# A macaron layer on 8 cores: attention in turns of two slots, with a ratio of softmax sums

## What was changed

- The loops of the attention go over 32 turns of two slots. TensorE computes the two scores of the next turn one after the other, then weighs V, then transposes the two slots of the turn before, one into psT and one into psY, then fills.
- For all pairs but the last, the first exponentials stay unscaled. The second ones are multiplied by `ratio` = -lam x sum1 / sum2 and added. The factor 1/sum1 is put on later: the reciprocals go to DRAM with one transfer for each head (4 bytes an element) and come back as rows broadcast over 64 partitions (`o_scale`), and VectorE multiplies the weighed V by them (`raw_o`), from PSUM to SBUF. The high and low parts of the output are taken from there, and kept for each pair in the room of used weights.
- GpSimd scales and adds six of eight slots (one scaling and one addition a slot instead of up to two and one). VectorE mixes two of eight, with one instruction and no scaling ahead of it. The last eight slots are scaled as before, on GpSimd, and mixed on VectorE.
- ScalarE makes all copies of transposed tiles.
- The fills of V go to psO (two of them ahead of the loop), those of queries and keys to psM. The projections move to psM, after the last fill: three of the eight pairs in turns 28 to 30, the others behind the loop.

```diff
-    E1, E2 = 5, 4
+    E1, E2 = 6, 4
...
+    o_raw, o_scale = m.sb("o_raw", [P, S]), m.sb("o_scale", [P, S])
+    scale_rows = nc.dram_tensor("scale_rows", (PAIRS, 2, S), F32, kind="Internal").ap()
+
+    o_hi, o_lo = ([w[:, 2 * g:2 * g + 2].rearrange("p h c -> p (h c)") for g in range(PAIRS)] for w in (wqk_hi, wqk_lo))
...
+    psH, psL = [psM[:, 0:HS], psO[:, 0:HS]], [psY[:, 0:HS], psO[:, 0:HS]]
+    psR = [psY[:, 0:HS], psA[0][:, 0, 0:HS]]
...
+    TURNS = SLOTS // 2
+
+    M_AT = {}
+    for h in range(2, H):
+        M_AT[2 * h - 5], M_AT[2 * h - 4] = ("k", h), ("q", h)
+
+    V_EARLY = [(("v", 0), psY), (("v", 1), psT)]
+    V_AT = {n: ("v", n + 2) for n in range(2 * J - 2)}
+    M_HEADS = FIRST + [M_AT[t] for t in sorted(M_AT)]
+    M_ORDER = FIRST + [use for use, _ in V_EARLY]
+    for t in range(-1, TURNS):
+        M_ORDER += [at[t] for at in (M_AT, V_AT) if t in at]
...
-    MIX, MIX_V, TURN, COPY, M_READ = 1, 3, 4, 5, 1
-
-
-    WEIGH = [(13, 13), (15, 13), (17, 14), (19, 14)]
-    O_HIGH, O_LOW, O_PROJECT = (20, 15), (21, 16), (22, 17)
+    TURN, COPY = 1, 2
+
+
+    WEIGH = [(6, 6), (7, 6), (8, 7), (9, 7)]
+
+    O_RAW, O_HIGH, O_LOW = 10, 11, 12
+    PROJECT = {28: (0,), 29: (1,), 30: (2,)}
...
+        return psT[:] if i % 2 == 0 else psY[:].rearrange("p (k q) -> p k q", q=P)
+
+    MIXED_V = (1,5)
+    COPIED_V = ()
...
+    def whole(i):
+
+        return i >= 2 * QT * LAST
+
+    def mixed_by_vector(i):
+        return whole(i) or i % 8 in MIXED_V
+
+    def scaled_by_pool(i):
+        return whole(i) or not mixed_by_vector(i)
...
+        for g in range(LAST):
+            slots = slice(2 * QT * g, 2 * QT * (g + 1))
+            sp.wait_ge(ratio_done, QT * (g + 1))
+            with nc.allow_non_contiguous_dma("one value for each row of a score tile"):
+                for n in range(2):
+                    sp.dma_start(scale_rows[g, n].rearrange("(t p) -> p t", p=P),
+                                 recips[:, 2 * QT * g + QT * n:2 * QT * g + QT * (n + 1), 0]).then_inc(rows_out, DMA)
+            sp.wait_ge(rows_out, 2 * DMA * (g + 1))
+            wait(sp, o_raw_done, g)
+            for n in range(2):
+                sp.dma_start(o_scale[n * D:(n + 1) * D], scale_rows[g, n].rearrange("(a q) -> a q", a=1).to_broadcast([D, S])).then_inc(rows_in, DMA)
...
+            if not scaled_by_pool(i):
+                return
+            if whole(i):
+                pool.wait_ge(recip_done, i // 2 + 1)
+                nc.gpsimd.tensor_scalar(e2[:, i % E2], e2[:, i % E2], recips[:, i, 1:2], minus_lam[:], ALU.mult, ALU.mult).then_inc(e2_scaled, 1)
+            else:
+                pool.wait_ge(ratio_done, i // 2 + 1)
+                nc.gpsimd.tensor_scalar(e2[:, i % E2], e2[:, i % E2], ratio[:, i % E1:i % E1 + 1], 1.0, ALU.mult, ALU.mult).then_inc(e2_scaled, 1)
+                pool.wait_ge(e2_scaled, count(scaled_by_pool, i))
                 nc.gpsimd.tensor_tensor(e1[:, i % E1], e1[:, i % E1], e2[:, i % E2], ALU.add).then_inc(probs_pool, 1)
...
-        def reciprocals(i):
-            dve.wait_ge(exp_done, 2 * i + 2)
-            nc.vector.reciprocal(recips[:, i % E1], sums[:, i % E1]).then_inc(recip_done, 1)
-            if scaled_by_vector(i):
-                dve.wait_ge(recip_done, i + 1)
-                nc.vector.tensor_scalar(e2[:, i % E2], e2[:, i % E2], recips[:, i % E1, 1:2], minus_lam[:],
-                                        ALU.mult, ALU.mult).then_inc(e2_dve, 1)
+        def reciprocals(t):
+            two, ring = slice(2 * t, 2 * t + 2), slice(2 * t % E1, 2 * t % E1 + 2)
+            dve.wait_ge(exp_done, 4 * t + 4)
+            nc.vector.reciprocal(recips[:, two], sums[:, ring]).then_inc(recip_done, 1)
+            if not whole(2 * t):
+                dve.wait_ge(recip_done, t + 1)
+                nc.vector.scalar_tensor_tensor(ratio[:, ring], sums[:, ring, 0], minus_lam[:], recips[:, two, 1],
+                                               ALU.mult, ALU.mult).then_inc(ratio_done, 1)
 
         def mix(i):
-            dve.wait_ge(*e2_scaled(i))
-            nc.vector.scalar_tensor_tensor(e1[:, i % E1], e1[:, i % E1], recips[:, i % E1, 0:1], e2[:, i % E2],
-                                           ALU.mult, ALU.add).then_inc(probs_dve, 1)
+            if whole(i):
+                dve.wait_ge(e2_scaled, count(scaled_by_pool, i))
+                nc.vector.scalar_tensor_tensor(e1[:, i % E1], e1[:, i % E1], recips[:, i, 0:1], e2[:, i % E2],
+                                               ALU.mult, ALU.add).then_inc(probs_dve, 1)
+            else:
+                dve.wait_ge(ratio_done, i // 2 + 1)
+                nc.vector.scalar_tensor_tensor(e1[:, i % E1], e2[:, i % E2], ratio[:, i % E1:i % E1 + 1], e1[:, i % E1],
+                                               ALU.mult, ALU.add).then_inc(probs_dve, 1)
...
+        def raw_o(g):
+            dve.wait_ge(rows_in, 2 * DMA * (g + 1))
+            dve.wait_ge(pv_done, g + 1)
+            wait(dve, o_lo_done, g)
+            nc.vector.tensor_tensor(o_raw[:], psO[:], o_scale[:], ALU.mult).then_inc(o_raw_done, 1)
+
         def low_o(g):
             dve.wait_ge(o_hi_done, g + 1)
-            nc.vector.scalar_tensor_tensor(o_lo[:], psO[:], bv_s[:, g:g + 1], f32(o_hi[:]), ALU.add, ALU.subtract).then_inc(o_lo_done, 1)
+            nc.vector.scalar_tensor_tensor(o_lo[g], o_raw[:], bv_s[:, g:g + 1], f32(o_hi[g]), ALU.add, ALU.subtract).then_inc(o_lo_done, 1)
...
-            for i in range(DVE_STEPS):
-                if i < SLOTS:
-                    maximum(i)
-                if i == 0:
-                    low_m(FIRST[-1], FIRST_BANK[-1])
-                if (past := slot_due(i, MIX)) is not None:
-                    reciprocals(past)
-                past = SLOTS - 1 if i == SLOTS else slot_due(i, MIX_V)
-                if past is not None and mixed_by_vector(past) and (past < SLOTS - 1 or i == SLOTS):
-                    mix(past)
-                if (g := pair_due(i, O_LOW)) is not None:
+            for t in range(TURNS):
+                if t > 0:
+                    reciprocals(t - 1)
+                if t < TURNS:
+                    maximum(2 * t)
+                    if t == 0:
+                        low_m(FIRST[-1], FIRST_BANK[-1])
+                if t - 2 in M_AT:
+                    low_m(M_AT[t - 2])
+                if t < TURNS:
+                    maximum(2 * t + 1)
+                if t == 0:
+                    for use, bank in V_EARLY:
+                        if on_vector(use):
+                            copy_v(use, bank)
+                if t - 1 in V_AT and on_vector(V_AT[t - 1]):
+                    copy_v(V_AT[t - 1])
+                if (g := pair_due(t, O_RAW)) is not None:
+                    raw_o(g)
+                if t > 0:
+                    for past in (2 * t - 2, 2 * t - 1):
+                        if mixed_by_vector(past):
+                            mix(past)
+                for past in (2 * t - 2 * COPY, 2 * t - 2 * COPY + 1):
+                    if past >= 0 and copied_by_vector(past):
+                        copy_p(past)
+                if (g := pair_due(t, O_LOW)) is not None:
                     low_o(g)
...
+            for t in range(TURNS):
+                if t == COPY:
                     act.wait_ge(a_lo_done, len(A_PIECES))
-                for past in copied_at(i):
-                    if not copied_by_vector(past):
+                if t < TURNS:
+                    exps(2 * t)
+                    exps(2 * t + 1)
+                if t == 0:
+                    for use, bank in V_EARLY:
+                        if not on_vector(use):
+                            copy_v(use, bank)
+                if t - 1 in M_AT:
+                    high_m(M_AT[t - 1])
+                for past in (2 * t - 2 * COPY, 2 * t - 2 * COPY + 1):
+                    if past >= 0 and not copied_by_vector(past):
                         copy_p(past)
-                if i - M_READ in M_AT:
-                    use = M_AT[i - M_READ]
-                    if use[0] != "v":
-                        high_m(use)
-                    elif not on_vector(use):
-                        copy_v(use)
-                if i < SLOTS:
-                    exps(i)
-                if (g := pair_due(i, O_HIGH)) is not None:
+                if t - 1 in V_AT and not on_vector(V_AT[t - 1]):
+                    copy_v(V_AT[t - 1])
+                if (g := pair_due(t, O_HIGH)) is not None:
                     high_o(g)
-                if (half := half_due(i, LAST_O_HIGH)) is not None:
-                    act.wait_ge(wo_done, LAST)
-                    act.wait_ge(pv_done, LAST + half + 1)
-                    nc.scalar.activation(o_hi[:, cols[half]], psH[half], ACT.Identity, bias=bv_s[:, LAST:LAST + 1]).then_inc(o_hi_done, 1)
-                if (half := half_due(i, LAST_Y)) is not None:
-                    act.wait_ge(wo_done, LAST + half + 1)
```

(144 more changed lines are left out.)

78 lines of the change are left out of this document (26 added, 52 removed).

## The program it belongs to

```python
x = x + 0.5 * ffn(layernorm(x))
z = layernorm(x)
A1, A2 = Q1 @ K1.T * s, Q2 @ K2.T * s            # 16 heads, 512 x 512 each, d = 64
P = softmax(A1) - lam * softmax(A2)
O = P @ V                                        # 64 columns a head
Y = concat_heads(O) @ Wo + bo
x = x + layernorm(Y) * gamma_beta * (1 - 0.8)
x = x + 0.5 * ffn(layernorm(x))
```

## Where the time went without the edit

| what | value |
|---|---|
| median of 3 runs | 335.29 us (335.28 to 335.52) |
| profiled execution, its time | 335.48 us |
| span of its slowest core (all cores 332.0 to 333.3) | 333.3 us |
| granted clock of TensorE, mean of that core | 0.998 |
| TensorE (PE) busy, whole span | 319.3 us (96%) |
| VectorE (DVE) busy | 262.1 us (79%) |
| ScalarE (ACT) busy | 259.1 us (78%) |
| GpSimd (POOL) busy | 218.8 us (66%) |
| PE, DVE, ACT, POOL busy in 185 to 195 us, inside the attention | 10.00, 8.66, 8.96, 8.65 us of 10 |
| chain that ended last, share of the span | PE 82%, DVE 11%, ACT 3% |

### Its profile

How to read it: one execution, slowest core, us unless ns; L and a number is a source line. 1 busy time by engine, 2 the same in 40 slices (tenths; PEclk the granted TensorE clock), 3 DMA queues, 4 the chain that set the end, 5 groups by cost and what they waited for, 6 DMA issues and landing times.

```text
span 333.3 us, 5208 instructions; the slowest of 8 cores (332.0 to 333.3 us)
## 1 busy us (share of the span) xinstructions
PE 319.3 (96%) x1652; PEld 216.0 (65%) x1652; DVE 262.1 (79%) x496; ACT 259.1 (78%) x566; POOL 218.8 (66%) x203
## 2 busy tenths in 40 slices
PE   8999999999898999999999999999898999999996
PEld 8688788887455554555554555554467788888884
DVE  3876789886889898899988888988896676666663
ACT  2878888884689987999989899898854377777762
POOL 2535677993199796999998898879952135555510
PEclk9999999999999999999999999999999999999999
DMA  6486756430000030000300000000000003332000
GB/s 158 154 219 126 213 141 156 115 94 3 0 2 2 0 94 3 0 0 2 84 15 0 0 2 1 3 0 0 2 0 4 0 0 84 104 95 96 3 0 31
DMA packets 21532, 16.73 MB, mean 50 GB/s; under 512 B 3289, under 2 KB 17410, under 8 KB 21506
## 3 DMA queue, kind: packets, MB, share of 16 engines
q1 hardware_dynamic: 21506, 16.41, 18.5%
HBM read 16.14 MB, written 0.26 MB: 49 GB/s over the span
## 4 chain that ended last, share of the span: by engine, by line
PE 82%; DVE 11%; ACT 3%; POOL 1%; issue 1%; DVEq 0%; POOLq 0%; ACTq 0%
PE psA L896 13%; PE psA L35 9%; PE psO L922 8%; PE psA L36 8%; PE psA L39 8%; PE psT L913 8%; PE psY L35 5%; PE psY L39 5%; PE psY L36 5%; DVE neg_max L550 3%; PE psM L35 3%; PE psT L803 2%; DVE e L557 2%; PE psM L39 2%; PE psM L36 2%; DVE k_lo L540 1%
## 5 line engine op out<-in xcount | busy, mean ns | idle before, releaser
L550 DVE TENSOR_REDUCE neg_max<-psA 128x1 f32<-128x512 f32 x128 | 82.0, 682 | 10.5 <-PE psA L896 10.0
L739 ACT ACTIVATE e<-psA,neg_max 128x512 f32<-128x512 f32 x128 | 87.2, 695 | 3.1 <-DVE neg_max L550 2.5
L512 DVE TENSOR_TENSOR e<-psA,e 128x512 f32<-128x512 f32 x64 | 44.2, 691 | 36.1 <-ACT e L695 26.4
L430 POOL TENSOR_TENSOR e<-e 128x512 f32<-128x512 f32 x48 | 63.2, 1316 | 5.6
L695 ACT ACTIVATE e<-psA 128x512 f32<-128x512 f32 x64 | 38.3, 599 | 24.6 <-PE psA L39 22.7
L424 POOL TENSOR_SCALAR e<-e,recips 128x512 f32<-128x512 f32 x48 | 42.2, 879 | 18.6 <-DVE recips L554 18.5
L746 ACT ACTIVATE room<-psT 128x512 f32<-128x512 f32 x60 | 36.6, 610 | 9.2 <-PE psT L913 9.0
L402 POOL TENSOR_TENSOR wd_lo<-raw_d,wd_hi 128x512 fp32r<-128x512 f32 x15 | 20.9, 1394 | 31.9 <-ACT wd_hi L680 31.9
L913 PE MATMUL psT<-ident,e 128*128 128x128 f32 x240 | 39.3, 286 | 0.1
L913 PEld LDWEIGHTS psT<-ident,e 128*128 128x128 f32 x240 | 25.2, 140 | 21.9 <-issue 20.1
L402 POOL TENSOR_TENSOR wg_lo<-raw_g,wg_hi 128x512 fp32r<-128x512 f32 x15 | 21.9, 1460 | 20.7 <-ACT wg_hi L680 20.7
(11 more groups left out here) (178 smaller groups left out, 724.1 us busy)
## 6 DMA issues: line engine op xcount, KB each, us to landing
raw_g<-in_L_ffn_Wg_dram SPq DMA_DIRECT2D x16, 256.0 KB, 3.1
raw_u<-in_L_ffn_Wu_dram SPq DMA_DIRECT2D x16, 256.0 KB, 3.7
raw_d<-in_L_ffn_Wd_dram SPq DMA_DIRECT2D x16, 256.0 KB, 4.8
room<-in_L_attn_Wq_dram SPq DMA_DIRECT2D x4, 256.0 KB, 7.7
room<-in_L_attn_Wk_dram SPq DMA_DIRECT2D x4, 256.0 KB, 7.0
room<-in_L_attn_Wv_dram SPq DMA_DIRECT2D x2, 256.0 KB, 5.9
room<-in_L_attn_Wo_dram SPq DMA_DIRECT2D x2, 256.0 KB, 5.8
x_a<-in_L_attn_X_dram SPq DMA_DIRECT2D x2, 128.0 KB, 2.5
```

Source lines behind the costliest of these rows:

```text
L430: nc.gpsimd.tensor_tensor(e1[:, i % E1], e1[:, i % E1], e2[:, i % E2], ALU.add).then_inc(probs_pool, 1)
L512: nc.vector.tensor_tensor(hid[:, g % 2], psU[g % 2], gate[:, g % 2], ALU.mult).then_inc(hid_done, 1)
L550: nc.vector.tensor_reduce(neg_max[:, i % E1, n:n + 1], psA[i % 2][:, n], axis=AX_X, op=ALU.max, negate=True).then_inc(max_done, 1)
L739: nc.scalar.activation(e, psA[i % 2][:, n], ACT.Exp, bias=neg_max[:, i % E1, n:n + 1], accum_out=sums[:, i % E1, n:n + 1]).then_inc(exp_do ...
```

## Measured

Slower: a run takes 3.0% more time than it did.

The kernel became slower. Its four runs took 345.1, 345.9, 348.8 and 351.3 us (median 347.4) against 335.4 before. The two longer ones, in which some cores had a lower granted clock, are left out of the ratio, which is 1.030, 95% interval 1.028 to 1.033. The spans of the eight cores, 332.0 to 333.3 us before, now lie between 334.6 and 343.3 us, though all run the same program: something irregular has come in.

The account below looks back on a forecast made before the run. TensorE bounded the attention at 4.85 us a turn; ScalarE and VectorE would take over at 4.55. Savings of 9.6 us for pace and about 2 for waits, less about 3 for the tail, gave about 8.5 less: 327 us, range 321 to 334.

Parts of the forecast that it names:

- The step that failed: Reciprocals' trip through DRAM during the attention loop: has several turns of time, stays off the path; no cost was put on it.
- The rival I named: Attention turns end in ratio, two GpSimd mixes (4.2 us), transposes, copy; TensorE waits; turn 5.0 us, kernel 342; slower: 0.12.
- The pace of the turns: Attention loop: 4.55 us a turn of two slots, 0.3 less than before, over 32 turns: 9.6 us.
- 2 for waits: Attention loop: the occasional waits for VectorE before a weighing go too, about 2 us.
- The grouping: TensorE in the attention: sets of transposes in a row save 0.31 us a turn, two scores in a row up to 0.2.
- My 0.87 for eight transposes: TensorE in the attention: eight transposes in a row took 0.87 us, two sets of four 1.18; saves 0.31 a turn.
- The bound: Attention turn passes from TensorE (4.2 to 4.35 us) to others: ScalarE 4.7 less some tenths, VectorE about 4.4, loop about 4.5.
- One term of it: VectorE in the attention: in most turns one more operation of 0.7 to 0.8 us, besides maxima, low part and small sums.
- The tail: Behind the attention loop: four projections of 0.7 us, and the last pair's halves no longer overlap; together about 3 us longer.

## Review

### Why the prediction was wrong

**The main cause.** The change lost because of the fourteen transfers that write the reciprocals to DRAM, 512 elements of 4 bytes each, side by side. A pair of them takes 15.6 to 22.4 us to complete (the first pair, over the eight cores), and in kernels that have them TensorE's semaphore updates reach the other engines up to 7.2 us late, so that these stand idle though their input is ready; in kernels without them no update is late. With the whole trip of the reciprocals through DRAM taken out the changed kernel took 331.0 us instead of 345.1 to 345.9; with the reads kept and only the writes gone 331.1 us; with the same writes in pieces of 32 bytes 330.9 us; and the old kernel with only such writes added took 360.0 us at the least instead of 335.5.

**The step that failed.** "The DRAM trip of the reciprocals has several turns of time and stays off the path." The first half was nearly right: the product with the rows comes six turns after the writes are issued, and on the slowest core no row of waits shows it waiting for them; on five other cores it waits for the rows 0.6 to 3.1 us in all, and with pieces of 32 bytes on none. The second half is the miss. I asked only whether the data would be there in time, and priced the transfers at zero for everyone else; they cost 14 to 15 us. Off the path by its data, the transfer still disturbed engines that had nothing to do with it. "DMA: Bandwidth & Descriptors" of the Trainium skill says in its section "Specifications" that below 512 bytes the DMA does read-modify-write. No run here shows a read-modify-write itself. The changed kernel's 16.4 us from issue to completion for elements of 4 bytes would fit it, but the runs with 32 bytes (1.9 us) and with 4 bytes set apart (2.4 us) are just as far below 512 and fast; the measurement decides, and small size alone is not the cost. Why it is TensorE's updates that are held up, why not from the start of the stretch, and whether the writes of one core hold up another, no run explains.

**The rival I named** was also not it. I had the slower case as turns of 5.0 us, through two mixes on GpSimd, transposes and copies. Without the writes a turn takes 4.69 us, so these waits never added up to that. That the 342 us I gave for it lie near the measured 345 is chance.

**The pace of the turns was nearly right.** I said 4.55 us instead of 4.85. By the starts of the exponentials, two slots take 4.69 us in the changed kernel without the trip (24 slots from 144.3 to 200.6 us), and before it 4.89 (24 slots from 148.2 to 206.9). The loop became 9.7 us shorter (155.7 to 146.0), where I had summed 9.6 for the pace and 2 for waits. The grouping did less for TensorE than I took: two sets of transposes 1.03 us instead of 1.18, two scores back to back 1.58 to 1.76 instead of 1.78. My 0.87 for eight transposes was misread: that row stands directly behind four others of the same run (0.44 from 245.15), so the time that a first set takes to start is not in it. The bound moved to the chain of VectorE and ScalarE, as forecast, so this hardly shows in the time. One term of it was mis-sized. The chain of the changed kernel without the trip, through two turns, the second with a low part of the output (start, duration, engine, tile, line):

```profile
194.58 1.20 DVE neg_max L538 x2
195.78 0.66 DVE k_lo L528
...
199.07 1.20 DVE neg_max L538 x2
200.27 0.66 DVE q_lo L528
200.92 1.19 DVE neg_max L538 x2
202.12 1.69 DVE wqk_lo L573
204.16 1.20 DVE neg_max L538 x2
```

The turn from 194.58 to 199.07 takes 4.49 us, the one from 199.07 to 204.16 takes 5.09. The difference is the last operation, 1.69 us of the chain, which I had at 0.7 to 0.8. Its timeline:

```profile
201.98 1.29 POOL L417 TENSOR_TENSOR e<-e 128x512 f32<-128x512 f32 x1
202.04 1.77 DVE L573 SCALAR_TENSOR_TENSOR wqk_lo<-o_raw,bv_s,wqk_hi 128x512 fp32r<-128x512 f32 x1
...
237.78 0.74 DVE L573 SCALAR_TENSOR_TENSOR wqk_lo<-o_raw,bv_s,wqk_hi 128x512 fp32r<-128x512 f32 x1
```

And the same step in the kernel before (nanoseconds: least, median, most):

```profile
L573 DVE SCALAR_TENSOR_TENSOR o_lo<-psO,bv_s,o_hi x7: 732/739/744, 141.2 to 246.9; 128x512 fp32r<-128x512 f32 x7
```

GpSimd's addition, which reads two operands from SBUF, starts 0.06 us ahead and ends at 203.27; VectorE's operation lasts 0.54 us beyond that, 1.77 in all. At 237.78, with GpSimd idle, it takes 0.74. Before the change the same step took the output from PSUM and one operand from SBUF and cost 0.74 us each time; now both come from SBUF. "SBUF — State Buffer" of the Trainium skill states in its section "Who interferes with whom" that a VectorE instruction with two SBUF inputs contends with a GpSimd instruction that reads SBUF, and that whoever comes second waits. The trace agrees: 1.77 us where GpSimd came first, 0.74 where it was idle. It happened five of the seven times, at 0.6 us a turn some 3 us in all.

**The tail was about right, and one item was missing.** From the start of the last exponential to the first statistics of the output it takes 13.9 us instead of 10.3 (247.77 less 233.86, and 253.93 less 243.64): 3.6 us more, where I said 3. Behind it comes something I had not counted. The windows at the start of the second feed-forward, same kernel and core:

```profile
253.00:255.00 2.00, 0.44 (x4) 0.31 (x4) 1.67 (x8) 0.00 (x0) 0.65 (x1) 1.00 0.01 4
255.00:257.00 2.00, 1.87 (x13) 1.52 (x12) 1.36 (x4) 0.77 (x2) 0.07 (x1) 0.84 0.00 0
257.00:259.00 2.00, 2.00 (x6) 1.61 (x6) 0.00 (x0) 0.42 (x1) 0.00 (x0) 0.50 0.00 0
```

TensorE is busy only 0.44 us of the two in 253 to 255, and then the granted clock is 0.50 in 257 to 259. In the old kernel the windows of 2 us between 255 and 267 us have at least 1.71 us busy and a clock of 1.00. Here the 45 transposes that keep TensorE busy at this place end at 253.0, before the work that follows is ready at 254.6. From the first statistics to the end it takes 81.3 us instead of 79.4. What the clock costs of that, the other cores of the same execution show: on three of them (0, 4 and 7) the clock stayed at 1.00 here, and they take 79.8 us; on the five where it fell, 81.3 to 81.5. So about 1.5 us are the clock's. The three have the same 45 transposes and about the same idle time behind them, so the idle time makes the drop possible here and doesn't always bring it; no run took it out. So without the writes: 9.7 less in the loop, 3.6 and 1.9 more behind it, together 4.2 less, as the spans say (333.3 and 329.1). I had 8.5 less.

**What the number was worth.** The range of 321 to 334 holds the kernel without its small writes, 331.0, and not the one that was made. A chance of 0.12 for slower was too small for a change that brings in a kind of transfer, small writes to DRAM, of which the profile of before had no row at all.

### What to carry to other kernels

- A transfer that is early enough is not yet free. Look at how many separate pieces it writes next to each other in DRAM: 512 elements of 4 bytes side by side cost this kernel 14 to 15 us, and 128 pieces of 32 bytes nothing. Let a partition write what it has in one piece, or set the pieces apart, and let the reader sort it out.
- When engines stand with no local releaser, compare the end of the work that they wait for with the time of the semaphore event, and look which transfers are open at that time. If only the spans of the cores scatter where they hadn't before, look for the same.
- When an operand moves from PSUM to SBUF on VectorE while GpSimd is at work, price the operation at its time plus what is left of GpSimd's.

### What the runs showed of the hardware that I had not expected

- Writes of 4 bytes side by side in DRAM, 1,024 in two transfers, complete in 15.6 to 22.4 us although their packets are moved within 1.0 us; 64 bytes apart in 2.4 to 5.3 us; 1,024 pieces of 16 bytes side by side in 5.0 to 7.2 us; 256 pieces of 32 bytes in 1.9 to 3.0 us. (The first pair of transfers on each of eight cores.)
- In the kernels with 4-byte writes side by side, semaphore updates by TensorE landed up to 7.2 us after the end of the matmul (236 late ones over the eight cores of the changed kernel), while no update by VectorE, ScalarE or GpSimd was late. On one core two came 3 us late for work that had ended 3 us after the core's own writes were complete.
- In the old kernel such writes, with no reader, cost at least 24.5 us (360.0 against 335.5), more than in the changed one. That stays open.
- After about the same idle time of TensorE, in one execution of one kernel, the granted clock fell to 0.50 on five cores and stayed at 1.00 on three. The rest of the kernel took 81.3 to 81.5 us on the five and 79.8 on the three.
